# A token-mixing layer with routed experts on one core: first loads regrouped, second pair embedded ahead of the first norm

## The chip, the cores and the metric

One NeuronCore of a Trainium2 chip. The metric is the device time of one execution in microseconds (us). The kernel runs once per launch and works on all eight images of the batch.

## What is computed

The reference, cut to its steps (B = 8 images, D = 256, 16 heads of 16, 8 experts of width 1024):

```python
tokens = einsum('bnf,df->bnd', patches(x), w) + b          # 36 patches of an image, 768 values each
h = concat([cls_token, tokens], axis=1) + pos              # 37 rows
h = concat([h, txt], axis=1)                               # 37 + 128 = 165 rows an image
h = h + attention(layernorm(h), W_qkv, W_o)                # rotary on Q and K, causal softmax
z = layernorm(h)
e = argmax(z @ router_w + router_b)                        # one expert a row
a, g = split(z @ w1[e] + b1[e], 2)
h = h + (a * sigmoid(g)) @ w2[e] + b2[e]
```

## The kernel before

The images go through in four pairs (PAIRS = 4). A pair is held as three tiles of 128 rows: rows 0 to 127 of each image, and one tile for the last 37 rows of both, image 0 at partition 0 and image 1 at partition 64 (TAILS). So a tile that has both tails spans PR = 64 + 37 = 101 partitions. Attention of the four pairs comes first and in a written order; while pair i is in its softmax (attend), parts of pair i + 1 and i + 2 are placed among its steps. After it come the experts in a loop over tiles of 208 rows. This case is about what stands ahead of attend(0).

Each engine has a program written out by hand, and waits for the others by semaphores (the `wait_ge` lines); an engine runs its program strictly in order. SyncE (SP), ScalarE (ACT) and GpSimd (POOL) can issue DMAs, each on a queue of its own; in the page q1 is SP's, q10 ACT's and q0 POOL's.

- SP (L493 to L509): patches of pair 0, its text (two loads of 91 rows, L464, then two of 37 rows, L468), the constants (one load of 692 KB), w_qkv (768 KB), router weights and bias, w_o (256 KB), the biases b1 (64 KB), then patches of pair 1, which wait until embed(0) has read the one patch buffer (L457), text of pair 1, b2, and 12 pieces of the first expert's weights, of 256 KB each.
- ACT (L708 to L715): the embedding weights in three loads of 256 KB, four loads for class token and bias (1 + 36 rows, twice), and the positions twice, as 37 rows each for the two halves of the tile. Then it splits w_qkv into a high and a low f16 part (L717, high; VectorE makes the low one at L1171), and waits for all casts of constants.
- DVE (VectorE): clears, then 12 casts of constants and head_sel (L939 to L947), the sum of positions and biases (L1166, in halves of 37 rows), embedding(0) (L970: embedded patches plus positions into h), first_moments(0) (L951, L955), the low weights, the norm xn(0) (L961) once POOL has rstd (L547, L549), low_xT(0) (L979), then rotary(0, t) for t = 0, 1, 2 (L996 to L1009), embedding(1), first_moments(1), and in project_out(-1) the copies of turned K (L1013) and the maxima of the scores (L1029).
- PE (TensorE), L1308 to L1333 and L1666 on: embed(0) (12 matmuls, L1316), wait for all casts, turn_xn(0) (6 transposes, L1321), project(0, t) (12 matmuls at L1301 for each of three t), embed(1), then project_out(-1): turn_pack(0, 0), (0, 1) and (0, 2) (16 transposes each, L1381), scores(0, [0]) and on.
- ACT between them: the transposed xn in f16 (L725), the values (L730), the high part of Q and K (high_pack, L742; POOL makes the low one, L596), the turned Q of tiles 0 and 1 (L748), and the tails of Q and K (L750, L754), for which score group 1 waits.

## Time and profile before

| | us |
|---|---|
| median of 3 runs | 354.16 |
| lowest, highest run | 351.77, 355.36 |
| the profiled execution | 355.26 |
| its span, first to last instruction | 353.0 |
| PE, PEld (weight loads), DVE, ACT, POOL busy in it | 280.4, 226.8, 201.7, 143.1, 158.0 |

The chain of waits of the page gives its share of the span by engine: PE 59%, DVE 12%, DMA 11%, issue 7%, POOL 4%, ACT 2%. Busy time is an average over stages with different limits; the question here is which wait ends last in the first 50 us.

### The profile page before, as it was taken

The numbers are of one execution on the slowest core, as the hardware profiler recorded it, in microseconds if no ns is written. First come the engines' busy times: TensorE is split into PE (matmuls) and PEld (weight loads), VectorE is DVE, ScalarE is ACT, GpSimd is POOL, SyncE is SP. The second block draws the span as 40 slices with busy tenths as digits, with TensorE's granted clock in tenths as the row PEclk, the third lists the DMA queues.
The fourth block names the chain that finished last, engine by engine and source line by source line (L and its number), as shares of the span: only waits on it lengthen the run. The fifth ranks groups of instructions, "written<-read, shape, count | busy, mean of one in ns | idle before, by whom it ended". The sixth has DMA issues, their size and how long they took to land.

```text
span 353.0 us, 9030 instructions
## 1 busy us (share of the span) xinstructions
PE 280.4 (79%) x3260; PEld 226.8 (64%) x3261; DVE 201.7 (57%) x444; ACT 143.1 (41%) x250; POOL 158.0 (45%) x182
## 2 busy tenths in 40 slices
PE   2207877998899969995883679979999999999930
PEld 1104645695578746773662569878998989898920
DVE  5174877478767895688333447174846556483300
ACT  1011634473367327741730317073545446372200
POOL 6025540171335553425234235554564656474352
PEclk9755998999899989996888559999999999999985
DMA  6757110101010000100176701188879777741110
GB/s 179 246 166 253 55 42 2 37 4 35 7 36 8 17 23 18 26 17 24 32 247 180 262 13 16 48 251 256 278 223 293 200 248 238 226 143 47 42 45 23
DMA packets 30606, 39.78 MB, mean 113 GB/s; under 512 B 6687, under 2 KB 19781, under 8 KB 30570
## 3 DMA queue, kind: packets, MB, share of 16 engines
q10 hardware_dynamic: 13598, 18.36, 17.2%
q1 hardware_dynamic: 13708, 15.55, 14.3%
q0 software_dynamic: 3264, 5.39, 5.3%
q8 instruction: 22, 0.36, 0.5%
q14 instruction: 14, 0.11, 0.1%
HBM read 35.24 MB, written 4.46 MB: 112 GB/s over the span
## 4 chain that ended last, share of the span: by engine, by line
PE 59%; DVE 12%; DMA 11%; issue 7%; POOL 4%; ACT 2%; ACTq 1%; POOLq 1%; DVEq 0%; SPq 0%
PE SC L1301 16%; PE PV L1724 6%; PE X L1724 6%; DVE smax L1029 6%; DMA pos_sb<-in_pos 4%; DMA id_list<-ids,place 3%; PE SC L1381 3%; PE PV L1301 2%; PE SC L1536 2%; DMA xn<-rows_h,idx_h 2%; PE PV L1316 2%; PE X L1301 2%; PE X L1321 2%; PE X L1631 2%; PE SC L1548 2%
## 5 line engine op out<-in xcount | busy, mean ns | idle before, releaser
L1301 PE MATMUL SC<-w_emb_hl,w_hi 128*128 128x208 f16 x512 | 71.4, 257 | 4.0 <-issue 2.2
L1301 PE MATMUL SC<-w_emb_hl,w_lo 128*128 128x208 f16 x256 | 65.7, 257 | 0.0
L1301 PEld LDWEIGHTS SC<-w_emb_hl,w_hi 128*128 128x128 f16 x512 | 48.7, 100 | 6.3 <-issue 2.6
L866 ACT ACTIVATE w_emb_hl<-SC,b_gate 128x208 f32<-128x208 f32 x64 | 27.6, 432 | 55.2 <-PE SC L1301 53.4
L596 POOL TENSOR_TENSOR pack<-qk,pack 128x256 f16<-128x256 f32 x24 | 15.6, 672 | 56.2 <-ACT pack L742 56.2
L1266 DVE SCALAR_TENSOR_TENSOR w_lo<-w_raw,w_hi 128x1024 f16<-128x1024 f32 x28 | 34.4, 1227 | 9.4 <-ACT w_hi L887 9.4
L1724 PE MATMUL PV<-w_raw,u 128*104 128x256 f32 x128 | 38.5, 382 | 0.0
L1239 DVE SCALAR_TENSOR_TENSOR u<-SC,b_lin,w_emb_hl 128x208 f32<-128x208 f32 x64 | 25.8, 429 | 21.7 <-ACT w_emb_hl L866 21.4
L1724 PE MATMUL X<-w_raw,u 128*104 128x256 f32 x128 | 38.1, 379 | 0.0
L1029 DVE TENSOR_REDUCE smax<-SC 128x8 f32<-128x1024 f32 (+2 forms) x28 | 31.6, 1155 | 4.0 <-PE SC L1416 4.0
L697 POOL DMA_INDIRECT out<-O,idx_out x16 | 25.9, 1616 | 11.6 <-issue 11.3
L887 ACT ACTIVATE w_hi<-w_raw 128x1024 f16<-128x1024 f32 x28 | 29.3, 1047 | 0.0
L1321 PE MATMUL X<-C,xn 128*128 128x128 f32 x48 | 10.3, 359 | 22.5 <-DVE xn L961 22.5
L664 POOL DMA_INDIRECT w_emb_hl<-rows_x,idx_x x18 | 21.4, 1189 | 11.4 <-POOL idx_x L652 8.7
L1301 PEld LDWEIGHTS SC<-w_emb_hl,w_lo 128*128 128x128 f16 x256 | 25.5, 100 | 0.2
L1724 PEld LDWEIGHTS X<-w_raw,u 128*104 128x104 f32 x128 | 21.8, 170 | 5.9
L836 ACT ACTIVATE w_raw<-SC 128x990 f32<-128x990 f32 (+1 forms) x24 | 21.3, 906 | 9.5 <-PE SC L1548 9.5
L674 POOL DMA_INDIRECT xn<-rows_h,idx_h x18 | 19.4, 1079 | 11.0 <-POOL idx_h L652 8.3
L1724 PEld LDWEIGHTS PV<-w_raw,u 128*104 128x104 f32 x128 | 20.5, 170 | 4.4
L1321 PEld LDWEIGHTS X<-C,xn 128*128 128x128 f32 x48 | 7.0, 182 | 24.7 <-issue 24.4
L557 POOL TENSOR_SCALAR xn<-h,mv,rstd 128x256 f32<-128x256 f32 x18 | 21.9, 1224 | 0.6
L1301 PE MATMUL PV<-wq_h,xT 128*128 128x512 f16 (+1 forms) x56 | 16.3, 355 | 5.9 <-DVE xT L979 5.5
(213 smaller groups left out, 581.7 us busy)
## 6 DMA issues: line engine op xcount, KB each, us to landing
w_raw<-in_w ACTq DMA_DIRECT2D x64, 256.0 KB, 5.1
w_raw<-in_w SPq DMA_DIRECT2D x32, 256.0 KB, 6.1
patch_sb<-in_patches SPq DMA_DIRECT2D x4, 303.0 KB, 4.0
rows_h<-h SPq DMA_DIRECT2D x8, 128.0 KB
rows_x<-x_hl SPq DMA_DIRECT2D x8, 128.0 KB
w_emb_hl<-in_w_emb ACTq DMA_DIRECT2D x3, 256.0 KB, 5.1
w_raw<-in_w_qkv SPq DMA_DIRECT2D x1, 768.0 KB, 13.2
h<-in_txt SPq DMA_DIRECT2D x8, 91.0 KB
```

Of the source, the lines that this page charges most:

```text
L557: pool.tensor_scalar(dst[:, t, :], src[:, t, :], mvt[:, t, 0:1], rs[:, t:t + 1], ALU.subtract, ALU.mult).then_inc(done.sem, 1)
L664: pool.indirect_dma_start(out=Xg[:, s, :], out_offset=None, in_=rows_x[:, :], in_offset=bass.IndirectOffsetOnAxis(ap=idx_x[:, s:s + 1], ax ...
L697: pool.indirect_dma_start(out=out[:, :], out_offset=bass.IndirectOffsetOnAxis(ap=idx_out[:, s:s + 1], axis=0), in_=yo[:, s, :], in_offset= ...
L836: act.activation(by_parity(P32[:, n // 3, h:h + 2 * nj, :]), SC[(n + 7) % 2][:, :, 0:nj * S].rearrange("p a (b q) -> p a b q", b=nj), ACT. ...
L866: act.activation(sigm[:, k % 2, :], up_banks[k % 4][:, TT:2 * TT], ACT.Sigmoid, scale=1 / WS, bias=b1_gate[u][:, k:k + 1]).then_inc(sig_do ...
L887: act.activation(w_hi[1 - u][:, piece], w_raw[1 - u][:, piece], ACT.Copy, scale=WS).then_inc(ew_hi.sem, 1)
L1029: dve.tensor_reduce(smax[:, tile, h:h + 2 * nj].rearrange("p (j a) -> p a j", a=2), SC[n % 2][:, :, 0:nj * width].rearrange("p a (j k) -> ...
L1239: dve.scalar_tensor_tensor(out=u32[:, k, :], in0=up_banks[k % 4][:, 0:TT], scalar=b1_lin[u][:, k:k + 1], in1=sigm[:, k % 2, :], op0=ALU.ad ...
L1266: dve.scalar_tensor_tensor(out=w_lo[1 - u][:, piece], in0=w_raw[1 - u][:, piece], scalar=WS, in1=w_hi[1 - u][:, piece], op0=ALU.mult, op1= ...
L1301: ins = pe.matmul(dst, a, b, start=(n == 0), stop=(n == len(terms) - 1))
L1321: ins = pe.transpose(bank[:, at + 128 * c:at + 128 * c + 128], src[:, t, 128 * c:128 * c + 128], const("ident"))
L1724: ins = pe.matmul(y_banks[s][0:HT, 0:D], u32[:, k, HT * s:HT * s + HT], w2_raw[u][:, k, :], start=(k == 0), stop=(k == 7))
```

## The change

- **Loads.** Positions and biases come prepared by the host in one array of 101 rows of 2 x 256 values, the first half positions, the second class token or bias, with zero rows between the two tails; one SP load (2 KB a row) behind the text of pair 0 takes the place of the six ACT loads. The constants are reordered; the first 192 columns (identity, cosines, sines; 96 KB) come in a load of their own behind the positions, the rest behind the patches of pair 1. w_qkv, router weights and bias, w_o and b1 move to ACT's queue behind the embedding weights. The patches of pair 1 have a second buffer in idle room of w_raw[1], and wait for nothing.
- **ACT** splits w_qkv in two instructions, and makes head_sel in place of DVE.
- **DVE** adds positions and biases in one instruction, makes the low weights in two around xn(0), does embedding(1) and first_moments(1) ahead of the rotary work, and makes 6 casts before it and 6 behind.
- **PE** does embed(1) right behind embed(0), into SC[1] (pair 0: X), and waits for the first constants alone before turn_xn(0). In project_out(-1), scores(0, [0]) now comes ahead of turn_pack(0, 2).

```diff
-for _name, _n in (("ident", 128), ("ident_x", 128), ("mask_main", MAIN), ("mask_main_x", MAIN), ("mask_t_main_x", MAIN), ("mask_tail", S), ("mask_t_main", S), ("mask_t_tail", TAIL), ("cos", 4 * 8), ("sin", 4 * 8),
+for _name, _n in (("ident", 128), ("cos", 4 * 8), ("sin", 4 * 8), ("ident_x", 128), ("mask_main", MAIN), ("mask_main_x", MAIN),
+                  ("mask_t_main_x", MAIN), ("mask_tail", S), ("mask_t_main", S), ("mask_t_tail", TAIL),
                   ("before", 128), ("head_rows", H), ("expert_m8", E), ("valid", 3), ("pad_place", 3),
...
+NFIRST = COLS["sin"][1]
...
-        cls_b_sb = sb("cls_b_sb", [128, D])
-        pos_sb = sb("pos_sb", [128, D])
+        pos_parts = sb("pos_parts", [128, 2, D])
+        pos_sb = pos_parts[:, 0, :]
...
+        patch_of = [patch_sb[:, :, :], spare[:, 2 * H * S:2 * H * S + KP * PR].rearrange("p (k n) -> p k n", k=KP)]
...
-        const_ready = sig("const_ready", 14)
-        split_h = sig("split_h", 1)
-        w_ready = sig("w_ready", 1)
-        pos_ready = sig("pos_ready", 2)
+        const_ready = sig("const_ready", 13)
+        heads_ready = sig("heads_ready", 1)
+        split_h = sig("split_h", 2)
+        w_ready = sig("w_ready", 2)
+        pos_ready = sig("pos_ready", 1)
...
-            return (PV if p else X)[0:PR, 0, 0:D]
+            return (X, SC[1], PV, PV)[p][0:PR, 0, 0:D]
...
             def load_patches(i):
-                sp.wait_ge(emb_ready.sem, emb_ready.before(i))
-                sp.dma_start(patch_sb[:, :, :], patches[bass.ds(i, 1)].rearrange("a p k n -> p (a k) n")
-                             ).then_inc(patches_in.sem, 16)
+                if i > 1:
+                    sp.wait_ge(emb_ready.sem, emb_ready.at(i - 2, 1))
+                sp.dma_start(patch_of[i % 2], patches[bass.ds(i, 1)].rearrange("a p k n -> p (a k) n")
+                             ).then_inc(patches_in[i % 2].sem, 16)
...
             load_patches(0)
             load_text(0)
-            for dst, src, done in ((C[:, :], consts, const_in), (wq_raw[:, :, :], w_qkv, wq_in), (rw_sb[:, :, :], router_w, rw_in),
-                                   (rb_sb[:, :], router_b.broadcast_to((128, E)), rb_in), (wo_sb[:, :, :], w_o, wo_in),
-                                   (b1_all[:, :, :], b1, b1_in)):
-                sp.dma_start(dst, src).then_inc(done.sem, 16)
+            sp.dma_start(pos_parts[0:PR, :, :], pos).then_inc(pos_in.sem, 16)
+            sp.dma_start(C[:, 0:NFIRST], consts[:, 0:NFIRST]).then_inc(first_consts_in.sem, 16)
             load_patches(1)
+            sp.dma_start(C[:, NFIRST:], consts[:, NFIRST:]).then_inc(const_in.sem, 16)
             load_text(1)
...
                 act.dma_start(w_emb_sb[:, 2 * n:2 * n + 2, :], w_emb[:, 2 * n:2 * n + 2, :]).then_inc(emb_w_in[n].sem, 16)
-            for u in range(2):
-                act.dma_start(cls_b_sb[TAILS * u:TAILS * u + 1, :], cls_b[0:1, :]).then_inc(cls_in.sem, 16)
-                act.dma_start(cls_b_sb[TAILS * u + 1:TAILS * u + EMB, :], cls_b[1:2, :].broadcast_to((EMB - 1, D))
-                              ).then_inc(cls_in.sem, 16)
-            for u in range(2):
-                act.dma_start(pos_sb[TAILS * u:TAILS * u + EMB, :], pos).then_inc(pos_in.sem, 16)
+            for dst, src, done in ((wq_raw[:, :, :], w_qkv, wq_in), (rw_sb[:, :, :], router_w, rw_in),
+                                   (rb_sb[:, :], router_b.broadcast_to((128, E)), rb_in), (wo_sb[:, :, :], w_o, wo_in),
+                                   (b1_all[:, :, :], b1, b1_in)):
+                act.dma_start(dst, src).then_inc(done.sem, 16)
             act.wait_ge(wq_in.sem, wq_in.at(0, 1))
-            act.activation(wq_h[:, :, :], wq_raw[:, :, :], ACT.Copy, scale=WS).then_inc(split_h.sem, 1)
-            act.wait_ge(const_ready.sem, const_ready.at(0, 14))
+            for c in range(2):
+                act.activation(wq_h[:, c, :], wq_raw[:, c, :], ACT.Copy, scale=WS).then_inc(split_h.sem, 1)
+            act.wait_ge(const_in.sem, const_in.at(0, 1))
+            act.activation(head_sel[:, :, :], const("head_rows").rearrange("p (h a) -> p h a", a=1
+                                                                           ).broadcast_to((128, H, 128)), ACT.Copy
+                           ).then_inc(heads_ready.sem, 1)
+            act.wait_ge(filled.sem, filled.at(0, 9))
...
-            dve.wait_ge(const_in.sem, const_in.at(0, 1))
             dve.memset(ones[:, :], 1.0).then_inc(const_ready.sem, 1)
-            for dst, name in ((ident, "ident"), (identb, "ident"), (ident_x, "ident_x"), (mask_main, "mask_main"),
-                              (mask_main_x, "mask_main_x"), (mask_t_main_x, "mask_t_main_x"), (mask_tail, "mask_tail"),
-                              (mask_t_main, "mask_t_main"), (mask_t_tail, "mask_t_tail"),
-                              (before, "before"), (base, "list_base"), (ids_f, "id0")):
-                dve.tensor_copy(dst[:, :], const(name)).then_inc(const_ready.sem, 1)
-            dve.tensor_copy(head_sel[:, :, :], const("head_rows").rearrange("p (h a) -> p h a", a=1
-                                                                            ).broadcast_to((128, H, 128))
-                            ).then_inc(const_ready.sem, 1)
+
+            def cast_constants(some):
+                dve.wait_ge(const_in.sem, const_in.at(0, 1))
+                for dst, name in some:
+                    dve.tensor_copy(dst[:, :], const(name)).then_inc(const_ready.sem, 1)
...
-            dve.wait_ge(pos_in.sem, pos_in.at(0, 2))
-            dve.wait_ge(cls_in.sem, cls_in.at(0, 4))
-            for u in range(2):
-                rows = slice(TAILS * u, TAILS * u + EMB)
-                dve.tensor_tensor(pos_sb[rows, :], pos_sb[rows, :], cls_b_sb[rows, :], ALU.add).then_inc(pos_ready.sem, 1)
-            dve.wait_ge(pos_ready.sem, pos_ready.at(0, 2))
+            dve.wait_ge(pos_in.sem, pos_in.at(0, 1))
+            dve.tensor_tensor(pos_sb[0:PR, :], pos_parts[0:PR, 0, :], pos_parts[0:PR, 1, :], ALU.add).then_inc(pos_ready.sem, 1)
+            dve.wait_ge(pos_ready.sem, pos_ready.at(0, 1))
             embedding(0)
             first_moments(0)
-            dve.wait_ge(split_h.sem, split_h.at(0, 1))
-            dve.scalar_tensor_tensor(out=wq_l[:, :, :], in0=wq_raw[:, :, :], scalar=WS, in1=wq_h[:, :, :],
-                                     op0=ALU.mult, op1=ALU.subtract).then_inc(w_ready.sem, 1)
+
+            def low_weights(c):
+                dve.wait_ge(split_h.sem, split_h.at(0, c + 1))
+                dve.scalar_tensor_tensor(out=wq_l[:, c, :], in0=wq_raw[:, c, :], scalar=WS, in1=wq_h[:, c, :],
+                                         op0=ALU.mult, op1=ALU.subtract).then_inc(w_ready.sem, 1)
+
+            low_weights(0)
             normed(0, h[0], xn, mv, rstd, xn_done, rsqrt1)
+            low_weights(1)
             low_xT(0)
+            embedding(1)
+            first_moments(1)
+            cast_constants(((ident, "ident"), (identb, "ident"), (ident_x, "ident_x"), (mask_main, "mask_main"),
+                            (mask_main_x, "mask_main_x"), (mask_tail, "mask_tail")))
+            for t in range(3):
+                rotary(0, t)
+            cast_constants(((mask_t_main_x, "mask_t_main_x"), (mask_t_main, "mask_t_main"), (mask_t_tail, "mask_t_tail"),
+                            (before, "before"), (base, "list_base"), (ids_f, "id0")))
             dve.wait_ge(rb_in.sem, rb_in.at(0, 1))
             dve.wait_ge(b1_in.sem, b1_in.at(0, 1))
-            for t in range(3):
-                rotary(0, t)
-            embedding(1)
-            first_moments(1)
             project_out(-1)
...
-                pe.wait_ge(patches_in.sem, patches_in.at(i, 1))
+                pe.wait_ge(patches_in[i % 2].sem, patches_in[i % 2].at(i // 2, 1))
                 pe.sem_inc(passed.sem, 1)
-                if i:
+                if i > 1:
                     pe.wait_ge(rope.sem, rope.at(i - 1, 3))
                 for c in range(KP):
                     if first_load and c % 2 == 0:
                         pe.wait_ge(emb_w_in[c // 2].sem, emb_w_in[c // 2].at(0, 1))
-                    ins = pe.matmul(emb_bank(i), patch_sb[:, c, :], w_emb_sb[:, c, :], start=(c == 0), stop=(c == KP - 1))
+                    ins = pe.matmul(emb_bank(i), patch_of[i % 2][:, c, :], w_emb_sb[:, c, :], start=(c == 0), stop=(c == KP - 1))
...
-                    if i == 1:
-                        pe.wait_ge(emb_added.sem, emb_added.at(1, 2))
-                    elif i > 1:
+                    if i > 1:
...
+                if t == 0 and i == 0:
+                    pe.wait_ge(emb_added.sem, emb_added.at(1, 2))
...
-                if following:
+                if i < 0:
+                    scores(0, [0])
+                    turn_pack(0, 2)
+                elif following:
                     turn_pack(i + 1, 2)
                     scores(i + 1, [0])
...
             embed(0, True)
-            pe.wait_ge(const_ready.sem, const_ready.at(0, 14))
+            embed(1)
+            pe.wait_ge(first_consts_in.sem, first_consts_in.at(0, 1))
+            turn_xn(0)
+            pe.wait_ge(w_ready.sem, w_ready.at(0, 2))
+            for t in range(3):
+                project(0, t)
             pe.wait_ge(filled.sem, filled.at(0, 9))
             pe.wait_ge(filled_too.sem, filled_too.at(0, 6))
-            turn_xn(0)
-            pe.wait_ge(w_ready.sem, w_ready.at(0, 1))
-            for t in range(3):
-                project(0, t)
-            embed(1)
+            pe.wait_ge(const_ready.sem, const_ready.at(0, 7))
+            project_out(-1)
+            pe.wait_ge(const_ready.sem, const_ready.at(0, 13))
+            pe.wait_ge(heads_ready.sem, heads_ready.at(0, 1))
             pe.wait_ge(wo_in.sem, wo_in.at(0, 1))
             pe.wait_ge(rw_in.sem, rw_in.at(0, 1))
-            project_out(-1)
             for i in range(PAIRS):
...
+    pos = np.zeros((PR, 2, D), x.dtype)
+    for lo in (0, TAILS):
+        pos[lo:lo + EMB, 0] = get("L0_tok_pos")
+        pos[lo, 1] = get("L0_tok_cls_token")
+        pos[lo + 1:lo + EMB, 1] = get("L0_tok_b")
```

## Rows read from the trace of the kernel before

**Rows 1.** the page: granted TensorE clock and DMA share in 40 slices of 8.8 us

```profile
PEclk9755998999899989996888559999999999999985
DMA  6757110101010000100176701188879777741110
```

**Rows 2.** chain that ended last, in time: start, length, what

```profile
5.43 15.10 DMA pos_sb<-in_pos
...
24.06 1.47 POOL rstd L547
...
30.10 4.00 PE PV L1301 x12
...
38.24 2.60 PE PV L1316 x12
...
44.06 1.07 PE SC L1381 x16
...
45.83 0.57 ACT KT L754
```

**Rows 3.** timeline, DMA issues of the ACT and SP queues: start, issuing time

```profile
2.17 1.36 ACTq L709 DMA_DIRECT2D w_emb_hl<-in_w_emb  x3
...
5.13 0.77 ACTq L715 DMA_DIRECT2D pos_sb<-in_pos  x2
...
5.65 0.43 SPq L498 DMA_DIRECT2D w_raw<-in_w_qkv  x1
...
12.57 4.83 SPq L468 DMA_DIRECT2D h<-in_txt  x2
```

**Rows 4.** stretches: length, busy times, granted clock, DMA share, GB/s

```profile
12.00:14.00 2.00, 0.00 (x0) 0.00 (x0) 0.00 (x0) 0.00 (x0) 0.00 (x0) 0.99 1.07 316
...
16.00:18.00 2.00, 0.00 (x0) 0.00 (x0) 1.37 (x12) 0.00 (x0) 0.00 (x0) 0.50 0.06 26
...
54.00:58.00 4.00, 1.72 (x33) 1.10 (x33) 3.79 (x9) 0.89 (x3) 0.00 (x0) 1.00 0.00 0
58.40:61.70 3.30, 3.16 (x43) 2.32 (x38) 1.24 (x2) 3.10 (x5) 0.51 (x1) 0.50 0.02 5
```

**Rows 5.** timeline of DVE: start, busy, what

```profile
16.71 0.16 DVE L944 CAST ident<-C 128x128 f16<-128x128 f32 x1
...
18.14 1.22 DVE L945 CAST head_sel<-C 128x2048 f16<-128x2048 f32 x1
...
20.55 0.87 DVE L1166 TENSOR_TENSOR pos_sb<-pos_sb,cls_b_sb 37x256 f32<-37x256 f32 x2 [1.20 <-DMA pos_sb<-in_pos]
21.46 0.87 DVE L970 TENSOR_TENSOR h<-X,pos_sb 37x256 f32<-37x256 f32 x2
...
23.70 1.73 DVE L1171 SCALAR_TENSOR_TENSOR wq_l<-w_raw,wq_h 128x1536 f16<-128x1536 f32 x1
26.54 1.06 DVE L961 TENSOR_SCALAR xn<-h,mv,rstd 128x256 f32<-128x256 f32 x3 [1.11 <-POOL rstd L549]
28.93 1.02 DVE L979 SCALAR_TENSOR_TENSOR xT<-X,xT 128x512 f16<-128x512 f32 x2 [1.34 <-ACT xT L725]
...
33.03 0.69 DVE L996 TENSOR_TENSOR rope_a<-PV,C 128x512 f32<-128x512 f32 x1 [3.08 <-PE PV L1301]
...
39.40 1.00 DVE L1009 TENSOR_TENSOR qk<-rope_a,rope_b 128x512 f32<-128x512 f32 x1
40.87 0.88 DVE L970 TENSOR_TENSOR h<-PV,pos_sb 37x256 f32<-37x256 f32 x2 [0.47 <-PE PV L1316]
...
43.22 1.29 DVE L1013 COPY KT<-SC 128x1024 f16<-128x1024 f16 x2
45.82 1.22 DVE L1029 TENSOR_REDUCE smax<-SC 128x8 f32<-128x1024 f32 x1 [1.30 <-PE SC L1416]
47.30 2.36 DVE L1029 TENSOR_REDUCE smax<-SC 128x8 f32<-128x1024 f32 x2 [0.26 <-PE SC L1416]
```

**Rows 6.** timeline of ACT, the eviction of the turned queries

```profile
41.76 1.95 ACT L748 ACTIVATE QT<-SC 128x1024 f16<-128x1024 f16 x2 [0.17 <-PE SC L1381]
```

More of the change, by code:

```diff
@@ L122, in before, with build @@
         return self.at(rnd, 0)
-def build(nc, patches, txt, w_emb, cls_b, pos, w_qkv, w_o, router_w, router_b, w1, b1, w2, b2, consts, slots, out):
+def build(nc, patches, txt, w_emb, pos, w_qkv, w_o, router_w, router_b, w1, b1, w2, b2, consts, slots, out):
     rows_x = nc.dram_tensor("rows_x", (NTOK + 1, 2 * D), F16).ap()
@@ L286, in build @@
         passed = sig("passed", 1)
+        first_consts_in = sig("first_consts_in", 1, 16)
         const_in = sig("const_in", 1, 16)
         emb_w_in = [sig(f"emb_w_in{n}", 1, 16) for n in range(3)]
-        cls_in = sig("cls_in", 4, 16)
-        pos_in = sig("pos_in", 2, 16)
+        pos_in = sig("pos_in", 1, 16)
         wq_in = sig("wq_in", 1, 16)
@@ L295, in build @@
         b1_in = sig("b1_in", 1, 16)
-        const_ready = sig("const_ready", 14)
-        split_h = sig("split_h", 1)
-        w_ready = sig("w_ready", 1)
-        pos_ready = sig("pos_ready", 2)
+        const_ready = sig("const_ready", 13)
[3 more added lines that the diff above has]
+        pos_ready = sig("pos_ready", 1)
         filled = sig("filled", 9)
         filled_too = sig("filled_too", 6)
-        patches_in = sig("patches_in", 1, 16)
+        patches_in = [sig(f"patches_in{n}", 1, 16) for n in range(2)]
         txt_in = [sig(f"txt_in{p}", 4, 16) for p in range(PAIRS)]
@@ L387, in build @@
         every = {
-            "sync": [passed, const_in, wq_in, wo_in, rw_in, rb_in, b1_in, patches_in, *txt_in, h_out, rows_out, *w1_in, *w2_in, *b2_in, first_in, second_in, idx_in, slots_in, early_in],
+            "sync": [passed, first_consts_in, const_in, pos_in, *patches_in, *txt_in, h_out, rows_out, *w1_in, *w2_in, *b2_in, first_in, second_in, idx_in, slots_in, early_in],
             "gpsimd": [cleared, idx_x_ready, idx_h_ready, idx_out_ready, filled_too, rsqrt1, rsqrt2, pack_lo, xn_done, xn2_done, x2_lo],
-            "scalar": [*emb_w_in, cls_in, pos_in, xT_hi, kT_tail, v_ready, pack_hi, qT_ready, mT_ready, exp_done, ot_odd, oT_ready, x2_hi,
-                       x2T_ready, ew_hi, gT_ready, sig_done, split_h],
+            "scalar": [*emb_w_in, wq_in, wo_in, rw_in, rb_in, b1_in, xT_hi, kT_tail, v_ready, pack_hi, qT_ready, mT_ready, exp_done, ot_odd, oT_ready, x2_hi,
+                       x2T_ready, ew_hi, gT_ready, sig_done, split_h, heads_ready],
             "vector": [const_ready, w_ready, pos_ready, xT_lo, emb_added, ln1, rope, qk_ready, kT_ready, max_done,
@@ L1777 @@
         "w_emb": chunks(get("L0_tok_w").T),
-        "cls_b": np.stack([get("L0_tok_cls_token"), get("L0_tok_b")]),
-        "pos": get("L0_tok_pos"),
+        "pos": pos,
         "w_qkv": chunks(qkv.T),
```

## The prediction, as made before the changed kernel ran

> **What bounds the kernel now.** I read the page's slices first, then the chain in order of time, then the queues' timeline, then stretches for the DMA share. The slices show where the kernel is not PE-bound: in the first 35 us the granted clock of PE is at half level for most of the time while DMA is 50 to 70% busy [rows 1]. The chain there has one large piece: the wait for the positions. Their second load is issued at 5.43 and the chain leaves it 15.10 later, at 20.53 [rows 2]. From there it runs through DVE's embedding, POOL's rstd (24.06), the norm and transposes, project(0) at 30.10, embed(1) at 38.24, then turn_pack(0, 2) at 44.06 and the turned tails of K at 45.83 [rows 2]. All that the change touches lies ahead of about 50 us; what comes behind has the same instructions, so the question is how much earlier or later the maxima of score group 1 start, at 47.30 before [rows 5].
>
> Why do 37 KB take 15 us? The DMA engines are full until about 14 us (share 1.07, 316 GB/s), but from 16 to 18 us the share is 0.06 at 26 GB/s while the positions are still under way [rows 4]. 0.06 is 1/16: one of sixteen engines works alone, at 26 GB/s. The loads of 37 rows are the candidates for what it still has to do: two of pair 0's text ahead of it, two of positions; that they lie on one engine is my reading of the 0.06. I count the bytes on this one engine up to the landing of the positions, taking 1/16 of each load of 128 rows, a thirteenth of those of 91 rows, a twelfth of those of 36, and all of a load of 37: embedding weights 49 KB, class token and bias 8, positions 76, patches 19, text 14 + 76, constants 44, w_qkv 49, w_o 14, small ones 1: 350 KB. Hence from the first packets (about 3.3 us) to 20 us some 21 GB/s, of which the alone part ran at 26. So the count fits the time.
>
> **The change, part by part.**
>
> *The new position load.* It is one load, but of 101 rows of 2 KB: 207 KB. No row shows a load of 101 rows. Its ends: on all sixteen engines it costs 207 KB at 316 GB/s, 0.7 us; on one engine 207 KB at 26 GB/s, 8.0 us [rows 4]. I take one engine, because the nearest row, 37 rows, behaves so. The count for the one engine is then: embedding weights 49, w_qkv 49 (now on ACT's queue, but on the same engine, taken turn by turn), w_o 16, b1 4, small ones 1, patches 19, text 14 + 76, positions 207: 435 KB. Constants (44) have gone behind the positions, and class token, bias and old positions (84) are gone, yet 85 KB are more than before: at 26 GB/s +3.2 us. The positions land at 20.5 + 3.2 = 23.7. Bounds of this term: -4.5 (sixteen engines) to +4.
>
> The page "DMA: Bandwidth & Descriptors" of the Trainium skill, section "Why a DMA increments its semaphore by 16 and not by 1", says that a load uses the largest number up to 16 that divides its partition count; 101 is prime as 37 is, so it gives one engine, as taken, and the 0.06 agrees for 37. The same page's "Rules for kernel authors" says to merge small loads into one large; by that alone the positions would come early, which is the second rival below.
>
> *SP's queue.* Behind the positions, on the same engine: first constants (6 KB) and patches of pair 1 (19 KB), +1.0: 24.7. The rest of the constants (38 KB), +1.5: 26.2. Text of pair 1 (14 + 76), +3.5: 29.7. SP itself will stand in issue, as at 12.57, where two loads took 4.83 to issue [rows 3]; that starves nobody, since the one engine has work throughout. The expert weights move some 8 us later and are asked for at 50 us, so this costs nothing; w_qkv, issued at 5.65 on SP before [rows 3], is needed only at 27 us and has cover of 8 us or more.
>
> *DVE ahead of the norm.* One add over 101 rows for two of 37: 0.87 becomes 0.43 [rows 5], from 23.7 to 24.15. Embedding(0) started at 21.46 [rows 5], so it is 2.7 late. Moments and POOL's rstd go with it; the norm starts at 26.54 + 2.7 = 29.25, its first tile is ready at 29.65. The low weights (1.73 [rows 5]) are cut in two; the first half hides behind POOL, the second behind the transposes. If that cover went, it would cost 0.9.
>
> *Embed(1) ahead of turn_xn(0).* 12 matmuls, 2.60 in the chain at the full clock [rows 2]. The engine is at half level from 14 us on [rows 1, 4], so 5.3 at most; from 24.7 to 29.8 (taking a late rise of the clock). turn_xn(0) can start at 29.8 where xn allows 29.65: a near tie, 0.15 lost, bounds 0 and 0.5. In return the clock should be at full level for project(0), whose first 12 matmuls took 4.00 at 30.10 [rows 2] and need 2.0. From the first transposes (27.09 before, 0.55 behind the start of the norm) to the end of low_xT (28.93 + 1.02 = 29.95 [rows 5]) 2.9 went; with the faster clock 2.5: 32.3, project(0) at 32.4. So far +2.3.
>
> *DVE from there.* Before, rotary began at 33.03, once PE had its first product, and ended at 40.40 [rows 5]: 6.8 of work, 0.6 of gaps. Now embedding(1) and moments(1) come first: they took from 40.87 to 43.22, 2.35 [rows 5]; text is there (29.7). 32.3 + 2.35 = 34.65. Then 6 casts. 12 casts went from 16.71 to 18.14, 0.12 each [rows 5]: +0.7, 35.4. By then the product is there at either clock. Rotary to 42.2, 1.8 later than before. 6 casts more, 42.9, K copies at 42.9 where they were at 43.22. Head_sel (1.22 on DVE [rows 5], perhaps 2 on ACT) goes into idle time of ACT before the transposes: nothing. Here the move of embedding(1) has given back what the load lost, but only for DVE.
>
> *ACT and the new order on PE.* high_pack(0, 2) and the turned Q go behind rotary: Q started at 41.76, 1.36 behind the end of rotary, and took 1.95 [rows 5, 6]; now 43.5 to 45.45. Scores group 0 waits for both Q tiles, and now stands ahead of turn_pack(0, 2): it runs 45.5 to 46.3, turn_pack(0, 2) 46.3 to 47.4 (1.07 [rows 2]), then ACT's two tails to 48.7 (before: from 45.13 to 45.83 + 0.57 = 46.40 [rows 2]), scores group 1 to 49.6 (0.9, as from 46.40 to 47.30). Its maxima start at 49.6 instead of 47.30: +2.3. In the old order turn_pack(0, 2) would start at 44.4 and the maxima at 47.7, so the order costs 1.9 of it. Group 0's maxima come at 46.3, against 45.82 [rows 5], and don't help: the chain goes on through group 1, scores 3 and the second norm's transposes.
>
> *Clock.* Between the end of project(0) (about 38.4) and 45.5 PE has only two turn_packs, some 2 us of work in 7. Before, it was busy 1.72 of the 4.00 us from 54 to 58, and the clock stood at 0.50 from 58.4 to 61.7 [rows 4]. I add 0.6 for a fall in part of the cases.
>
> **Sum.** +3.2 (load) -0.5 (one add) -0.4 (0.15 lost, faster transposes) = +2.3 at project(0); DVE then moves -0.5 at rotary's end (+1.8), -0.1 by ACT's tighter row, and the order of group 0 brings it to +2.3 at the maxima; clock +0.6: +2.9. Against the profiled execution, 355.26, that is 358.2; this execution stood 1.1 above the median 354.16, so for the median 357.0.
>
> **Rivals.**
> (a) *The clock falls in the hole.* Place: PE between 38.4 and 45.5. If it is granted half level for the scores and transposes from 45.5 on, the pieces on the chain (scores 0, 1 and 3, turn_pack(0, 2), turn_xn(1): about 0.75 x 3 + 1.07 + 0.6 = 3.9) double in most part, +3 instead of +0.6: 359.4 by the median. It decides from the point where the fall holds 3 us or more. For it: the stretch 54 to 58 [rows 4]. Against it: before, from 42 to 54 PE had gaps too and kept the level [rows 1]. Slower than before by over 1%.
> (b) *The load of 101 rows spreads.* 435 - 207 + 13 = 241 KB at 21 GB/s: positions at about 15 to 16, 4.5 to 5 earlier than before. Then turn_xn(0) waits for embed(1) (from 17 to 22.5), project(0) at 25.1, rotary to 34.9, maxima 1 at 42.3: -5, 349.2. For it: a single large load, and 37 rows don't prove 101. Against it: 0.06 in [rows 4]. Faster by over 1%.
> (c) *Later stages take it up.* A wait behind 50 us that ends on something else, or a lucky clock: 354.2, no change. Against it: PE is 59% of the whole chain.
>
> **Chances.** Forecast 0.50, (a) 0.22, (b) 0.15, (c) 0.13. The range: the forecast's own is 355 to 359.5; to leave out at most 0.2 it goes to 361 above and to 349 below. A measurement of this kernel can tell about 1% (3.5 us) from no change. Faster by over 1% (below 350.6): 0.17, nearly all of (b). Slower by over 1% (above 357.7): (a) and the upper edge of the forecast, 0.28. Within 1%: 0.55.
>
> **What would show it.** Right: the first DVE add at 23 to 24.5; a stretch of share 0.06 around 13 to 23 us; SP long in issuing at the positions; project(0) at 32 to 33 at the full clock; turn_pack(0, 2) behind scores 0, maxima 1 at 49 to 50. Wrong: the add before 18 (b); granted clock 0.5 between 42 and 52 (a); embed(1) starting long after the positions; or the same gap at 47.30 not found again at the start of the experts.

## The result, and the profile after

The changed kernel takes 359.89 us (median of 4 runs, 356.52 to 360.41), the kernel before 354.5 beside it: a ratio of 1.0125, 95% interval 1.0077 to 1.0174, so slower by 1.25%, by 0.8% at the least. The forecast was 357.0 with a range of 349 to 361. Here and below a ratio counts only runs within 1.5% of the fastest of their kernel, which leaves out one of 492.69 in the last kernel, while medians are over all runs. The profiled execution took 360.10 (span 358.0), the one before 355.26: +4.84.

The chain of the changed kernel in order of time (start, length, what), beside [rows 2]:

```profile
5.20 1.61 SPq L500
6.85 7.37 SPq L501
14.27 10.51 DMA w_raw<-in_patches
...
24.91 5.28 PE SC L1325 x12
...
46.63 1.47 PE SC L1390 x16
...
48.80 0.57 ACT KT L761
```

The wait for the positions is no longer in the chain by name, but its cause is: SP stands 7.37 us in issuing the first constants, behind the positions, and the patches of pair 1 then take 10.51 us to land, at 24.78. Embed(1) follows, 12 matmuls of 5.28 together, at half clock. The DMA share says why (length, busy times of PE, PEld, DVE, ACT, POOL, granted clock, DMA share, GB/s), beside the 0.06 of [rows 4]:

```profile
12.00:14.00 2.00, 0.00 (x0) 0.00 (x0) 0.00 (x0) 0.00 (x0) 0.00 (x0) 0.72 0.07 23
...
16.00:18.00 2.00, 0.00 (x0) 0.00 (x0) 0.00 (x0) 0.00 (x0) 0.00 (x0) 0.50 0.91 345
...
20.00:22.00 2.00, 0.00 (x0) 0.00 (x0) 0.00 (x0) 0.00 (x0) 0.00 (x0) 0.50 0.06 25
```

A share of 0.06 or 0.07 is that of one engine of sixteen. Now there are two stretches with one engine at work, at 12 to 14 and from 20 us on, at 23 to 25 GB/s. Between them, SP's queue moves again and the others get their part (16 to 18).

DVE's timeline (start, busy, what), beside [rows 5]:

```profile
23.80 0.42 DVE L1166 TENSOR_TENSOR pos_parts<-pos_parts 101x256 f32<-101x256 f32 x1 [15.02 <-DMA pos_parts<-in_pos]
24.26 0.87 DVE L973 TENSOR_TENSOR h<-X,pos_parts 37x256 f32<-37x256 f32 x2
...
28.53 1.06 DVE L964 TENSOR_SCALAR xn<-h,mv,rstd 128x256 f32<-128x256 f32 x3 [1.11 <-POOL rstd L553]
...
31.38 1.02 DVE L982 SCALAR_TENSOR_TENSOR xT<-X,xT 128x512 f16<-128x512 f32 x2 [0.92 <-ACT xT L732]
32.32 0.86 DVE L973 TENSOR_TENSOR h<-SC,pos_parts 37x256 f32<-37x256 f32 x2
...
35.47 0.69 DVE L999 TENSOR_TENSOR rope_a<-PV,C 128x512 f32<-128x512 f32 x1
...
41.83 1.00 DVE L1012 TENSOR_TENSOR qk<-rope_a,rope_b 128x512 f32<-128x512 f32 x1
...
43.41 1.28 DVE L1016 COPY KT<-SC 128x1024 f16<-128x1024 f16 x2
46.67 1.23 DVE L1032 TENSOR_REDUCE smax<-SC 128x8 f32<-128x1024 f32 x1 [1.98 <-PE SC L1425]
50.79 2.35 DVE L1032 TENSOR_REDUCE smax<-SC 128x8 f32<-128x1024 f32 x2 [2.89 <-PE SC L1425]
54.83 1.02 DVE L982 SCALAR_TENSOR_TENSOR xT<-X,xT 128x512 f16<-128x512 f32 x2 [1.69 <-ACT xT L732]
```

The add over the positions begins at 23.80, 3.25 later than before, at embedding(0) 2.80, at the first norm 1.99 (POOL's first instruction for rstd took 0.66, before 1.46), at low_xT(0) 2.45, at the end of rotary 42.83, 2.43. K copies begin at 43.41 where they began at 43.22. Group 0's maxima are 0.85 late, group 1's 3.49 (50.79 against 47.30), and the first low_xT of pair 1 starts at 54.83; before it was at 50.57 (the chain of before has it there, 1.02 long). So of 4.84 us, 4.26 are there by then. ACT's turned Q went from 41.76 [rows 6] to 43.92:

```profile
26.57 1.91 ACT L722 ACTIVATE head_sel<-C 128x2048 f16<-128x2048 f32 x1 [14.71 <-DMA C<-in_consts]
...
43.92 1.93 ACT L755 ACTIVATE QT<-SC 128x1024 f16<-128x1024 f16 x2
```

And PE's granted clock fell where the prediction had its hole (same columns as above):

```profile
38.00:40.00 2.00, 0.62 (x8) 0.34 (x5) 1.97 (x4) 1.10 (x3) 1.30 (x2) 1.00 0.63 189
...
44.00:46.00 2.00, 0.10 (x2) 0.10 (x4) 0.69 (x2) 1.85 (x3) 1.92 (x4) 1.00 0.66 175
46.00:48.00 2.00, 2.00 (x28) 1.58 (x26) 1.23 (x1) 0.00 (x0) 1.89 (x3) 0.75 0.07 22
48.00:50.00 2.00, 0.58 (x5) 0.28 (x6) 0.00 (x0) 1.24 (x2) 1.83 (x2) 0.50 0.05 17
...
52.00:54.00 2.00, 1.93 (x17) 1.40 (x18) 1.14 (x2) 0.00 (x0) 0.00 (x0) 0.54 0.00 0
```

PE is busy 0.62 us of the two from 38 on, 0.10 of the two from 44 on, and the clock is at half level, 1.2 GHz, from 47 to nearly 54 us. Before, it stayed at the full level there and fell only at 58.4 [rows 4].

### The profile page after: what moved, and what is told of

Its sections match the earlier page's. It is cut to its first block, busy times and chain, and to the rows that moved or that the text cites. A ratio compares the mean times of both kernels' runs of the same rounds, so it can differ in the third digit from the quotient of the medians.

```text
span 358.0 us, 9029 instructions
## 1 busy us (share of the span) xinstructions
PE 278.7 (78%) x3260; PEld 225.2 (63%) x3261; DVE 200.2 (56%) x443; ACT 145.0 (40%) x252; POOL 154.9 (43%) x182
## 3 DMA queue, kind: packets, MB, share of 16 engines
q0 software_dynamic: 3264, 5.39, 5.3%
## 4 chain that ended last, share of the span: by engine, by line
PE 56%; DVE 14%; DMA 9%; issue 8%; POOL 4%; ACT 3%; SPq 3%; ACTq 0%; POOLq 0%; DVEq 0%
PE SC L1310 16%; PE PV L1739 6%; PE X L1739 6%; DVE smax L1032 6%; DMA id_list<-ids,place 4%; DMA w_raw<-in_patches 3%; PE SC L1390 3%; PE SC L1545 2%; SPq L501 2%; PE SC L1419 2%; PE X L1640 2%; PE PV L1325 2%; PE X L1310 2%; PE SC L1557 2%; PE SC L1325 1%
## 5 line engine op out<-in xcount | busy, mean ns | idle before, releaser
L701 POOL DMA_INDIRECT out<-O,idx_out x16 | 23.9, 1495 | 11.6 <-issue 11.6
L678 POOL DMA_INDIRECT xn<-rows_h,idx_h x18 | 20.4, 1132 | 11.0 <-POOL idx_h L656 8.3
L1310 PE MATMUL PV<-wq_h,xT 128*128 128x512 f16 (+1 forms) x56 | 14.8, 327 | 6.1 <-DVE xT L982 5.7
L551 POOL TENSOR_SCALAR rstd<-mv 128x3 f32<-128x3 f32 x8 | 2.4, 299 | 39.1 <-DVE mv L958 39.0
L1545 PE MATMUL SC<-mT,head_sel 64*128 64x165 f16 (+1 forms) x256 | 17.0, 227 | 1.9 <-ACT mT L799 1.2
```

The source lines that it names most:

```text
L701: pool.indirect_dma_start(out=out[:, :], out_offset=bass.IndirectOffsetOnAxis(ap=idx_out[:, s:s + 1], axis=0), in_=yo[:, s, :], in_offset= ...
L1310: ins = pe.matmul(dst, a, b, start=(n == 0), stop=(n == len(terms) - 1))
L1545: pe.matmul(to, head_sel[rows, h + 2 * j + par, 0:nk], mT[rows, u, queries], start=(n < 6 and j == 0), stop=False, skip_group_check=True)
```

## The experiments

The measures in each trace, beside the run's time, are three starts on DVE: the first add over the positions, the first low_xT of pair 0 (28.93 before, 31.38 changed) and the first low_xT of pair 1 (50.57 before, 54.83 changed). The add says when the loads are done, the last how late the stage is, and the distance from one low_xT to the other how long the work between takes. Runs of one kernel spread by up to 9 us; those of before are from the same chip. In two rows ratio and median say different things: for the changed kernel with 128 rows the ratio rests on 3 of 12 runs and amounts to -5.4 us where the medians say -1.4, with 128 rows and the old order on 2 of 12, -6.7 against -2.2. Their times are known no better than that, and what is read from them below goes by the traces.

| kernel | median | before | difference | ratio, interval | add | low_xT 0 | low_xT 1 | distance |
|---|---|---|---|---|---|---|---|---|
| before | 354.5 | | | | 20.55 | 28.93 | 50.57 | 21.6 |
| changed | 359.9 | 354.5 | +5.4 | 1.0125, 1.0077 to 1.0174 | 23.80 | 31.38 | 54.83 | 23.4 |
| changed, 128 rows | 352.3 | 353.7 | -1.4 | 0.985, 0.980 to 0.990 | 16.79 | 24.86 | 49.01 | 24.1 |
| changed, old order | 356.2 | 353.7 | +2.5 | 1.005, 1.001 to 1.009 | 23.85 | 30.65 | 52.29 | 21.6 |
| before, 101 rows | 357.4 | 353.7 | +3.7 | 1.010, 1.007 to 1.014 | 24.71 | 32.70 | 55.05 | 22.3 |
| before, 128 rows | 350.0 | 353.7 | -3.7 | 0.991, 0.988 to 0.994 | 17.75 | 25.73 | 48.15 | 22.4 |
| changed, PE kept busy | 358.6 | 353.8 | +4.8 | 1.011, 1.006 to 1.016 | 23.43 | 30.88 | 52.57 | 21.7 |
| changed, 128 rows, old order | 351.6 | 353.8 | -2.2 | 0.981, 0.974 to 0.988 | 17.26 | 23.97 | 45.44 | 21.5 |
| changed, 128 rows, text cut | 348.4 | 353.8 | -5.4 | 0.984, 0.981 to 0.988 | 12.40 | 19.95 | 43.39 | 23.4 |
| changed, second pair late | 360.6 | 353.8 | +6.8 | 1.016, 1.011 to 1.021 | 23.97 | 31.09 | 57.06 | 26.0 |
| before, 128 rows, text cut | 348.3 | 355.3 | -7.0 | 0.983, 0.979 to 0.988 | 14.11 | 22.09 | 44.13 | 22.0 |
| changed, 128 rows, text cut, old order | 346.1 | 355.3 | -9.2 | 0.976, 0.971 to 0.981 | 13.41 | 21.34 | 41.66 | 20.3 |
| the same, PE kept busy | 345.1 | 355.3 | -10.2 | 0.973, 0.968 to 0.978 | 12.98 | 19.70 | 40.00 | 20.3 |

### Does the load of 101 rows sit on one engine?

Three kernels answer this. In the changed one the array is padded to 128 rows:

```diff
-            sp.dma_start(pos_parts[0:PR, :, :], pos).then_inc(pos_in.sem, 16)
+            sp.dma_start(pos_parts[:, :, :], pos).then_inc(pos_in.sem, 16)
...
-    pos = np.zeros((PR, 2, D), x.dtype)
+    pos = np.zeros((128, 2, D), x.dtype)
```

> The changed kernel with the position array padded to 128 rows (27 rows of zeros more), so that only the spread of this load over the DMA engines changes. Theory (load of 101 rows on one engine): first DVE add at about 15.5 instead of 23.80, project(0) at about 24.5 instead of 32.55, the run 6 to 8.5 us faster than the changed kernel, so 352 to 354 and level with or faster than the kernel before. Rival (the load is late for another reason, such as SP's issue or the total of bytes): the add stays at 22 to 24, the run within 1 us of the changed kernel.

```profile
16.79 0.42 DVE L1166 TENSOR_TENSOR pos_parts<-pos_parts 101x256 f32<-101x256 f32 x1 [8.01 <-DMA pos_parts<-in_pos]
...
49.01 1.02 DVE L982 SCALAR_TENSOR_TENSOR xT<-X,xT 128x512 f16<-128x512 f32 x2 [1.49 <-ACT xT L732]
```

27 rows more, and the positions are there 7.0 us sooner; the run is 7 us faster than the changed kernel by the medians (-1.4 against +5.4), more by the ratios. The rival is out. The add came 1.3 later than expected, project(0) at 26.03 instead of 24.5. SP's next issue behind the positions, of the first constants, took 7.37 us with 101 rows; here SP's timeline has 0.44:

```profile
6.64 0.44 SPq L501 DMA_DIRECT2D C<-in_consts  x1
```

In the kernel before, nothing but this load is exchanged, on ACT's queue where the six loads stood, and DVE adds once over its rows (cut; `pos` as in the change; n is 101 or 128):

```diff
-            for u in range(2):
-                act.dma_start(cls_b_sb[TAILS * u:TAILS * u + 1, :], cls_b[0:1, :]).then_inc(cls_in.sem, 16)
-                act.dma_start(cls_b_sb[TAILS * u + 1:TAILS * u + EMB, :], cls_b[1:2, :].broadcast_to((EMB - 1, D))
-                              ).then_inc(cls_in.sem, 16)
-            for u in range(2):
-                act.dma_start(pos_sb[TAILS * u:TAILS * u + EMB, :], pos).then_inc(pos_in.sem, 16)
+            act.dma_start(pos_parts[0:n, :, :], pos).then_inc(pos_in.sem, 16)
```

> The kernel before with its six ACT loads of class token, bias and positions replaced by one load of 101 rows of 2 KB, on the same queue at the same place; DVE adds once over 101 rows. Nothing else moves. Theory (101 rows sit on one engine): 123 KB more on that engine, 4.7 us at 26 GB/s, so the add starts at about 25 instead of 20.55; 0.45 is saved at the add; the run about 4 us slower than before, 358 to 359. Rival (one large load spreads): the add at 19.4, behind DVE's casts, the run 1.5 us faster.

> As the one before, but padded to 128 rows. Theory: the one engine has 68 KB less than in the kernel before, so constants land about 2 us earlier and w_qkv with them; DVE's casts end at about 17.5, the add starts then instead of at 20.55; the run 3 to 3.5 us faster than before, 351. Rival (the number of rows doesn't matter): equal to the kernel with 101 rows.

The one with 101 rows, DVE and a stretch:

```profile
22.08 0.17 DVE L933 MEMSET ones<- 128x128 f16 x1 [13.42 <-DMA C<-in_consts]
...
24.71 0.42 DVE L1157 TENSOR_TENSOR pos_parts<-pos_parts 101x256 f32<-101x256 f32 x1
```

```profile
20.00:22.00 2.00, 0.00 (x0) 0.00 (x0) 0.00 (x0) 0.00 (x0) 0.00 (x0) 0.50 0.07 27
```

The one with 128:

```profile
15.11 0.17 DVE L933 MEMSET ones<- 128x128 f16 x1 [6.45 <-DMA C<-in_consts]
...
17.75 0.42 DVE L1157 TENSOR_TENSOR pos_parts<-pos_parts 101x256 f32<-101x256 f32 x1
```

With 101 rows the add is at 24.71 (expected 25) and one engine works alone at 27 GB/s, share 0.07, until the constants are in; with 128 rows it is at 17.75 (expected 17.5). The runs took 357.4 (358 to 359 expected) and 350.0 (351). The two differ by 7.0 us at the add and by 7.4 in the time, for the same work and fewer bytes in the slower one. That is shown, then: the number of rows decides. What DVE waits for in this pair is not the positions but the constants, which are of 128 rows and on SP's queue: they let DVE go at 22.08 and at 15.11, and the add comes behind DVE's casts. So the load of 101 rows on ACT's queue held back a load of another queue by 7.0 us. The rule in the Trainium skill's "DMA: Bandwidth & Descriptors", section "Why a DMA increments its semaphore by 16 and not by 1" (the largest divisor up to 16), gives 1 engine for 101 and 16 for 128; the traces agree with it.

### The rest of the backlog: text rows

Each text load of 37 rows becomes one of 32 and one of 5 (cut; the number that is waited for goes from 4 to 6):

```diff
-                    sp.dma_start(h[i][TAILS * u:TAILS * u + TAIL, 2, :], img[MAIN - EMB:TXT, :]).then_inc(txt_in[i].sem, 16)
+                    for lo, hi in ((0, 32), (32, TAIL)):
+                        sp.dma_start(h[i][TAILS * u + lo:TAILS * u + hi, 2, :], img[MAIN - EMB + lo:MAIN - EMB + hi, :]
+                                     ).then_inc(txt_in[i].sem, 16)
```

> The changed kernel with 128 rows in the position load, and each text load of 37 rows cut into one of 32 and one of 5. Theory (37 rows sit on one engine, 32 spread): 70 KB less on the one engine ahead of the positions, at 21 to 26 GB/s 2.7 to 3.3 us: first DVE add at 13.5 to 14 instead of 16.79, embed(1) at about 14.5; no stretch of share 0.06 left in the first 20 us; the run 2.5 to 3.5 us faster than with 128 rows alone. Rival (the positions then wait for the bandwidth of all engines): the add at 15.5 to 16.5, the run 1 us faster at most.

```profile
12.40 0.43 DVE L1168 TENSOR_TENSOR pos_parts<-pos_parts 101x256 f32<-101x256 f32 x1 [3.62 <-DMA pos_parts<-in_pos]
...
43.39 1.02 DVE L984 SCALAR_TENSOR_TENSOR xT<-X,xT 128x512 f16<-128x512 f32 x2 [1.72 <-ACT xT L734]
```

```profile
12.00:14.00 2.00, 0.00 (x1) 0.00 (x0) 1.50 (x4) 0.23 (x1) 0.00 (x0) 1.00 1.06 420
...
16.00:18.00 2.00, 2.00 (x6) 1.38 (x5) 0.89 (x4) 1.14 (x1) 1.92 (x4) 0.50 1.07 259
```

The add is at 12.40, a further 4.4 earlier (2.8 to 3.3 were expected), and the DMA share stays full: no engine is left behind alone. Against 128 rows alone low_xT of pair 1 is 5.6 earlier and the median 4.0 lower; the ratios, 0.984 and 0.985, don't show it, so the worth of the cut in time is read from the next kernel. The same cut in the kernel before:

> The kernel before with one position load of 128 rows and each text load of 37 rows cut into 32 and 5; order of work as before. Theory (one engine's backlog is all that was wrong with the loads): constants land about 2.7 earlier than with 128 rows alone (15.11), the first add at 15 to 15.5 instead of 17.75, the run 2 to 3 us faster than that one, 347 to 348. Rival (DMA is bound by all engines here): the add at 17, the run within 1 us.

```profile
14.11 0.42 DVE L1159 TENSOR_TENSOR pos_parts<-pos_parts 101x256 f32<-101x256 f32 x1
...
44.13 1.02 DVE L975 SCALAR_TENSOR_TENSOR xT<-X,xT 128x512 f16<-128x512 f32 x2 [0.91 <-ACT xT L721]
```

The add is at 14.11, 3.6 earlier than with 128 rows alone (15 to 15.5 expected), again behind the constants and DVE's casts, which the kernel before has ahead of it. The run is 7.0 us faster than before with the order of work untouched, 3.3 more than with 128 rows alone (expected 2 to 3).

### The order of scores 0 and turn_pack(0, 2)

```diff
-                if i < 0:
-                    scores(0, [0])
-                    turn_pack(0, 2)
-                elif following:
+                if following:
                     turn_pack(i + 1, 2)
                     scores(i + 1, [0])
```

> The changed kernel with turn_pack(0, 2) ahead of scores(0, [0]) again. Theory (the new order puts the turned tails of K behind scores 0): maxima of group 1 start about 1.9 earlier than in the changed kernel (50.79), at 48.9 or, as PE's clock should then hold through these steps, at 48.2; the run 2 to 3 us faster, 357 to 358. Rival (order costs nothing, ACT's turned Q holds both): maxima 1 at 50.5 to 51, the run within 0.5 us.

```profile
23.85 0.42 DVE L1166 TENSOR_TENSOR pos_parts<-pos_parts 101x256 f32<-101x256 f32 x1 [15.07 <-DMA pos_parts<-in_pos]
...
30.65 1.02 DVE L982 SCALAR_TENSOR_TENSOR xT<-X,xT 128x512 f16<-128x512 f32 x2
...
52.29 1.02 DVE L982 SCALAR_TENSOR_TENSOR xT<-X,xT 128x512 f16<-128x512 f32 x2 [0.90 <-ACT xT L732]
```

```profile
42.00:44.00 2.00, 1.20 (x13) 0.93 (x10) 1.96 (x9) 1.87 (x3) 1.16 (x2) 0.51 0.10 30
```

The distance shrinks from 23.4 to 21.6, so the new order costs 1.8 (the sum had 1.9); the maxima of group 1 start at 49.03 (48.9 or 48.2 expected), and the run is 2.9 faster than the changed one by the differences to before. The clock was at half level from 42 to over 48 us here as well (the row above has its first two), so the expectation that it would hold was wrong, and the 1.8 is with a fall in both. Twice more:

> The changed kernel with 128 rows in the position load and with turn_pack(0, 2) ahead of scores(0, [0]). Theory: the gain of the order (1.8 on low xT of pair 1 beyond what the clock blurs) adds to that of the load: 1.5 to 2.5 us faster than with 128 rows alone, 346 to 350. Rival (both gains are the same wait): as with 128 rows alone, 348 to 352.

> The changed kernel with 128 rows, text loads cut, and turn_pack(0, 2) ahead of scores(0, [0]). Theory: as with cut loads, less 1.5 to 2.5 by the order: first low xT of pair 1 at 41 to 42 (43.39 there), the run 345 to 347. Rival (the order gains only when the clock happens to hold): within 1 us of 348.4.

```profile
13.41 0.43 DVE L1168 TENSOR_TENSOR pos_parts<-pos_parts 101x256 f32<-101x256 f32 x1 [4.62 <-DMA pos_parts<-in_pos]
...
21.34 1.02 DVE L984 SCALAR_TENSOR_TENSOR xT<-X,xT 128x512 f16<-128x512 f32 x2 [1.28 <-ACT xT L734]
...
31.80 1.00 DVE L1014 TENSOR_TENSOR qk<-rope_a,rope_b 128x512 f32<-128x512 f32 x1
...
38.40 2.36 DVE L1034 TENSOR_REDUCE smax<-SC 128x8 f32<-128x1024 f32 x2 [0.26 <-PE SC L1427]
...
41.66 1.02 DVE L984 SCALAR_TENSOR_TENSOR xT<-X,xT 128x512 f16<-128x512 f32 x2 [0.90 <-ACT xT L734]
```

```profile
30.00:45.00 15.00, 9.36 (x143) 6.45 (x143) 11.34 (x21) 7.46 (x12) 7.34 (x9) 1.00 0.05 15
```

With cut text the order brings the distance from 23.4 to 20.3, and the difference to before from -5.4 to -9.2. Of the changed kernels with nothing added on PE only this one kept the clock up to low_xT of pair 1: 1.00 from 30 to 45, the row above. So its 3.1 holds the order and a fall together. With 128 rows alone low_xT of pair 1 came 3.6 earlier (45.44) than in the new order, 2.7 of it in the distance, but the median only 0.8 (351.6, with 346 to 350 expected): its runs went from 344.9 to 354.3, and in which stage behind 50 us they differ is open.

### The embedding of the second pair

Undone in the changed kernel, with the loads and the order as changed (the edits on PE; DVE's embedding(1) and first_moments(1) go behind rotary likewise, and the waits as in the kernel before):

```diff
             embed(0, True)
-            embed(1)
...
                 project(0, t)
+            embed(1)
...
-            return (X, SC[1], PV, PV)[p][0:PR, 0, 0:D]
+            return (X, PV, PV, PV)[p][0:PR, 0, 0:D]
```

> The changed kernel with the second pair embedded late again: embed(1) behind project(0), into PV, and embedding(1) and first_moments(1) behind the rotary work; loads, casts and the order of scores 0 as changed. Theory (the move gives about 1 us back on DVE): project(0) starts about 0.5 earlier than at 32.55, but at half clock; rotary ends at about 42.8 as with the move, K copies begin 2.3 later, at 45.9; maxima of group 1 at about 51.5 where the changed kernel has 50.79, less what the clock gives, so the run 0 to 2 us slower than the changed kernel. Rival (the move costs, by holding turn_xn(0) and rotary): the run 1 to 2 us faster than the changed kernel.

```profile
57.06 1.02 DVE L982 SCALAR_TENSOR_TENSOR xT<-X,xT 128x512 f16<-128x512 f32 x2 [1.89 <-ACT xT L732]
```

The distance grows from 23.4 to 26.0: embedding early is worth 2.5 here, by 0.3 less for what it costs ahead (low_xT of pair 0 at 31.09, 31.38 with it). The clock fell in both. The maxima of group 1 came at 52.82 (about 51.5 expected, 50.79 in the changed kernel). The difference to before is 1.4 higher than the changed kernel's, which the intervals don't tell apart. The rival (the move costs) has nothing for it.

### The clock in the hole

22 matmuls whose results nobody reads stand in PE's waits (cut):

```diff
+            def keep_busy(n):
+                for _ in range(n):
+                    pe.matmul(PV[:, 0, :], ident[:, :], wq_h[:, 0, 0:512], start=True, stop=True)
...
                     turn_pack(i + 1, 0)
+                    if i < 0:
+                        keep_busy(6)
                     turn_pack(i + 1, 1)
...
                 if i < 0:
+                    keep_busy(10)
                     scores(0, [0])
                     turn_pack(0, 2)
+                    keep_busy(6)
```

> The changed kernel with 22 matmuls of 128x512 more on PE, whose results nobody reads (6 behind turn_pack(0, 0), 10 behind turn_pack(0, 1), 6 behind turn_pack(0, 2)), in the places where PE waits between 38 and 50 us. At the full clock they fill 4.8 us of waiting. Theory (rival a of the prediction: the clock falls in the hole): granted clock 1.00 through 42 to 54, turn_pack(0, 2) back from 1.5 to 1.05, first low xT of pair 1 0.8 to 1.5 earlier than 54.83, the run 1 to 2 us faster than the changed kernel, 357.5 to 358.5. Rival (the clock in this stretch costs nothing, since ACT and DVE set the pace): low xT within 0.3 of 54.8, the run within 0.5 us, or slower by what the added matmuls push back.

```profile
30.88 1.02 DVE L982 SCALAR_TENSOR_TENSOR xT<-X,xT 128x512 f16<-128x512 f32 x2 [0.80 <-ACT xT L732]
...
52.57 1.02 DVE L982 SCALAR_TENSOR_TENSOR xT<-X,xT 128x512 f16<-128x512 f32 x2 [0.91 <-ACT xT L732]
```

```profile
44.00:54.00 10.00, 7.83 (x100) 4.64 (x98) 5.20 (x7) 4.40 (x7) 5.13 (x6) 1.00 0.16 41
```

The granted clock is 1.00 through the ten microseconds from 44, where the changed kernel's rows above have 0.75 and 0.50, and the distance is 21.7 instead of 23.4: the fall cost 1.8 up to there; low_xT of pair 1 came 2.3 earlier in all (0.8 to 1.5 expected). Beside the other kernels: new order with a fall 23.4 (twice), and 24.1 with 128 rows alone, where the clock was down longer, from about 38 to nearly 48 us; without one 21.7; old order with a fall 21.6 and 21.5, without one 20.3. So the order costs 1.4 where the clock holds and 1.8 where it falls (2.7 between the two kernels with 128 rows alone), and the fall 1.8 in the new order and 1.2 in the old. Of these only the 1.8 of the fall and the 1.8 of the order are between kernels with the same loads and a single edit; the 1.4 and the 1.2 compare kernels with other loads, and hold as far as the distance doesn't depend on them. In the time the clock isn't resolved: +4.8 and +5.4 against before, with intervals that overlap nearly whole. On top of the best kernel:

> As the one before, with 14 matmuls more whose results nobody reads, in PE's waits behind turn_pack(0, 0), turn_pack(0, 1) and scores(0, [0]). Theory (the clock falls in the hole between project(0) and the scores, and costs 1 to 2 us): granted clock 1.00 from 30 to 45, first low xT of pair 1 about 1 earlier, the run 0.5 to 1.5 us faster and with less spread from run to run. Rival: no difference, or slower by 0.5 where the added matmuls stand in the way.

```profile
12.98 0.43 DVE L1168 TENSOR_TENSOR pos_parts<-pos_parts 101x256 f32<-101x256 f32 x1 [4.20 <-DMA pos_parts<-in_pos]
...
19.70 1.02 DVE L984 SCALAR_TENSOR_TENSOR xT<-X,xT 128x512 f16<-128x512 f32 x2
...
40.00 1.02 DVE L984 SCALAR_TENSOR_TENSOR xT<-X,xT 128x512 f16<-128x512 f32 x2 [0.90 <-ACT xT L734]
```

```profile
30.00:45.00 15.00, 11.80 (x153) 6.84 (x151) 11.45 (x19) 6.43 (x11) 6.64 (x8) 1.00 0.06 16
```

14 such matmuls, clock 1.00 from 30 to 45. But the kernel without them had held 1.00 there too, so this doesn't test the clock; the distance is the same 20.3, low_xT of pair 0 came 1.6 earlier (0.4 of it at the add), and the median is 0.9 lower, which the intervals don't tell apart.

## Where the prediction held, and which step was off

The time lies inside the stated range, but 2.9 above the forecast: +2.8 to the median before was forecast (357.0 against 354.16), +5.4 measured, nearly twice as much. "Within 1%" had a chance of 0.55 and "slower by over 1%" 0.28; it was 1.25% slower, with an interval that reaches down to 0.8%.

- **The position load on one engine, +3.2.** Measured +3.25 at the add (23.80; 23.7 forecast). Shown by both pairs with 101 and 128 rows. Its lower bound, -4.5 on sixteen engines, was also near: with 128 rows the add came at 16.79, 3.8 before that of the kernel before.
- **SP's queue.** Patches of pair 1 at 24.78 (24.7 forecast). That SP would stand in issue was right, that it "starves nobody" was not: from 12 to 14 us fifteen engines had nothing to do while SP stood 7.37 us in issuing the first constants. In the changed kernel this probably cost nothing, as the one engine was the last in any case; no run tests it.
- **Embed(1) and the norm.** 24.91 to 30.19 (24.7 to 29.8): the clock rose only at its end, so the full 5.3. The norm came 0.7 sooner than forecast, so turn_xn(0) waited 1 us for PE where I had a near tie; project(0) still started at 32.55 (32.4).
- **DVE to the end of rotary.** 42.83 (42.2). From its start the rotary work took 7.36, as long as before (7.37), where 6.8 was forecast without the gaps: the gaps for PE went, but the second addition took 1.10, before 0.75. The K copies were 0.5 off for it. The early embedding gave back over 2 us, as its undoing shows.
- **The order of scores 0, +1.9.** Measured 1.8 where the clock falls, about 1.4 where it holds: right in mechanism and nearly in size.
- **A term that the sum leaves out.** Its steps +1.8, -0.1 and +1.9 give +3.6 and not the +2.3 that it states. The working above it has the missing -1.3, in turn_pack(0, 2) at 44.4: with embedding(1) out of the way, less time passes between the end of rotary and the maxima of group 1. It came as worked out: 6.90 before (40.40 to 47.30), 5.60 in the kernel with 128 rows, cut text and the old order (32.80 to 38.40, its rows above).
- **Clock, +0.6.** This is the term that was mis-sized. The fall of rival (a) came, in the place that it named, from 47 to nearly 54 us, and cost 1.8 up to low_xT of pair 1, three times the 0.6 of the sum and less than the 3 that the rival gave it. The rival's 359.4 lies near the median of 359.89, but in part by luck, since 0.6 of the difference fell behind 55 us and 0.55 lies between the medians (+5.39) and the profiled executions (+4.84). The likeliest case, at 357.0, gave the fall too little weight (0.22). Without the fall the forecast had the stage 2.3 late; the kernel kept busy has it at 52.57, and 0.37 later with the add of the changed kernel, so +2.4.
- **Sum at low_xT of pair 1.** Up to low_xT of pair 0 +2.45 (31.38 against 28.93); then early embedding and the rest of the regrouping -1.3 (20.3 against 21.6), the order +1.4 (21.7), the fall +1.8 (23.4): +4.3, measured +4.26. The -1.3 and the +1.4 are taken from the kernel with other loads. The remaining 0.6 of the profiled difference fell behind 55 us. Its place was not found: between 50 and 210 us the mean granted clock is 0.87 before and 0.88 after, and runs of one kernel differ by more.
- **Rivals (b) and (c).** (b) is out for the kernel as it is, and true of its sibling with 128 rows: there the time was 1.4 below before by the medians, 5.4 by the ratio (5 forecast for a full spread); the text still sat on the one engine and the order still cost. (c) is out: the delay at 50 us is found again at the end within 1 us (4.26 and 4.84), and over all thirteen kernels the median less low_xT of pair 1 lies between 301.9 and 306.1.

## What to carry to other kernels

Before merging loads, look at the number of rows: a wait for a small load while the DMA share stands at 1/16 means that one engine is draining alone, and padding 101 rows to 128, or cutting 37 into 32 and 5, was worth more here than all reordering of work: 7.4 us between 101 and 128 rows and 3.3 for the cut, both in the kernel before, against 2.2 for the reordering, between the changed kernel and the kernel before when both have the better loads and the old order of scores 0 (-9.2 and -7.0). Work put in front of a step that feeds the slowest chain costs its full time, and its waits too, even if its engine seems idle (scores 0 ahead of turn_pack(0, 2), 1.4 to 1.8 us). The version with 128 rows, cut text and the old order ran in 346.1, faster than both kernels (ratio 0.976 to before); with PE kept busy 345.1.
